# Adding expert rows in DRAM with indirect accumulating DMAs instead of storing and gathering them, and moving two batches from the rear of the schedule to its front

## The chip, the cores and the metric

The kernel runs on one core of one Trainium2 chip. The metric is the device time of one execution in microseconds (us), lower is better. Before the change it is 2026.94 us, the median of three runs (2025.95 to 2027.17).

## The reference, cut to what matters

Two transformer-like layers on 8192 tokens of width 128. The change touches only the second: a 16-head attention over sequences of 256 tokens, and beside it a mixture of 8 experts (hidden width 512) of which each token uses its best two.

```
x  = x + L0_attn(xn) + L0_ffn(xn)            # layer 0, not touched
xn = layernorm(x)
# attention: 32 sequences of 256 tokens, 16 heads of width 8
scores = (q @ k.T) / sqrt(8) * exp(-|decay| * |i - j|);  out = softmax(scores) @ v;  attn = out @ out_w.T + out_b
# experts
logits = xn @ wg.T + bg;  vals, idx = top_k(logits, 2);  weights = softmax of the two, 0 elsewhere
for e in range(8):
    g, u = xn @ Wgate[e].T, xn @ Wup[e].T
    out += (g * sigmoid(g) * u) @ Wdown[e].T * weights[:, e:e+1]
x = x + attn + out
```

## The kernel before, in words

Layer 0 and the routing come first. Routing (one block, its DVE chain from L952) finds for each token its two experts, its place in each expert's list, the two weights `w1` and `w2`, and a table with the DRAM row and the weight column of each expert tile. `y` holds the normalised tokens in SBUF.

The layer-1 block then runs 32 attention batches (n = 0 to 31, `NB`), one sequence of 256 tokens each, of 16 units (s = 0 to 15, one head each). In unit s:

- PE computes the scores of head s (L1311, two matmuls), then turns head s-2 (L1272, four transposes), then does what two tables written by hand, `SLOT_OPS` and `TILE_OPS` (L1061 to L1067), put in that unit.
- DVE multiplies by the decay and takes the row maximum (L1539).
- The maximum is subtracted, by ACT (L1387) or by POOL (L1592).
- ACT takes the exponential of the turned scores (L1380).

PE may not score head s before DVE has done head s-2, and may not turn a head before its subtraction.

`SLOT_OPS` holds, for the next batch, its transposes nT (L1232), its q and k (L1235) and v (L1239), and for the current one the products with v (pv, L1280) and what follows (oT, aT, pr). q and k are cut into three bf16 parts by ACT and DVE (units 2 to 5); SP then stores them to DRAM (L1185, one DMA of 384 KB), waits, and reads them back in stacked form (L1190, twelve DMAs of 64 KB, each into 8 partitions). This is called the stack here; batch n+1 can't begin before its stack, issued in batch n, has landed.

There are three kinds of batch. The first five (`FREE`, kind FIRST) have no expert work; ACT subtracts, and POOL is busy scattering: 2 x 64 indirect DMAs (L1612) write each token's row to its two places in `moe_x_rows`, and 8 more (L1615) write padding. The next 23 (`MB`, kind MOE, called expert batches) compute 6 tiles of 128 expert rows each: a tile's x rows are loaded (L1169, by POOL), transposed (L1263), multiplied by gate and up weights (gu, L1249), made hidden (ACT L1371, DVE L1467 and L1469), turned (hT, L1254), and multiplied by the down weights (L1259). DVE copies the tile's y and the transposed x of the tile after next out of PSUM in one operation (L1475), and SP stores y to `moe_y_rows` (L1179). POOL subtracts. The last four (`LAST`, kind GATHER) have no tiles; ACT subtracts, POOL gathers y rows from DRAM by 128 indirect DMAs (L1636), 7 pairs in flight at most, DVE multiplies each by its weight and adds it to x (L1454, L1457), 14 tiles of 128 tokens per batch, and SP stores x to the output (L1212).

```
        for op, slots in (("hT", (2, 5, 7, 10, 12, 14)), ("gu", (0, 3, 5, 8, 10, 12)), ("yx", (4, 6, 9, 11, 13, 15))):
            for i, s in enumerate(slots):
                TILE_OPS.setdefault(s, []).append((op, i))
```

"yx" is the down product of tile i together with the transpose of tile i+2's x. Every engine works through its list in order; they meet at semaphores.

## Time and profile before

| | |
|---|---|
| median of 3 runs | 2026.94 us |
| span of the profiled execution | 2026.3 us (its own time is taken as the median, 0.6 us over the span) |
| busy share of the span | PE 74%, PE weight load 53%, DVE 68%, ACT 43%, POOL 46% |
| mean granted TensorE clock | 0.876 of 2.4 GHz |
| DMA | 91.84 MB, mean 45 GB/s |
| first scores of layer 1 | 706.10 us |
| 23 expert batches | 868.9 to 1845.3 us |
| last row maximum of batch 31 (DVE, L1539) | begins at 2006.18 us |

The page gives one profiled execution. A row of a timeline has the start, the length, the engine and line, the operation, and in brackets how long the engine had been idle and who released it. Busy time of PE is modelled. Shares are means over stages with different limits, so the stages are read one by one.

### The profile page before, as it was taken

What the parts mean: (1) busy time and instruction counts of PE and PEld (TensorE: products, weight loads), DVE (VectorE), ACT (ScalarE), POOL (GpSimd) and SP (SyncE); (2) the same over time, 40 slices, a digit from 0 to 9 for tenths busy, and PEclk for the clock granted to TensorE, in tenths of its full rate; (3) what the DMA queues carried; (4) which work ended last, traced back from release to release, by engine and by line L of the source; (5) the groups of instructions that cost most, each with busy time, mean ns of one, the idle gap of its engine ahead of it and who ended that gap; (6) DMA issues with size and microseconds to landing.
All of it is one profiled execution on the core that took longest, in us unless ns stands there. A gap on an engine that the chain in (4) does not pass through costs nothing.

```text
span 2026.3 us, 39750 instructions
## 1 busy us (share of the span) xinstructions
PE 1504.3 (74%) x9869; PEld 1077.5 (53%) x9870; DVE 1382.0 (68%) x4563; ACT 865.4 (43%) x1865; POOL 937.3 (46%) x1421
## 2 busy tenths in 40 slices
PE   2548565656546177789999999999999999897665
PEld 1437344544345055456666666666666666665443
DVE  7879899999956455556665666666566566665665
ACT  2432322322223077844444444444444444445664
POOL 1433444454410577644444444444444444445776
PEclk9769777777865588989999999999999999999877
DMA  3000000000030234422233222332223332223544
GB/s 103 0 0 0 1 0 0 0 0 0 0 117 17 48 89 86 93 46 44 48 53 49 45 42 39 56 50 46 43 39 54 48 50 45 39 50 67 100 111 95
DMA packets 105319, 91.84 MB, mean 45 GB/s; under 512 B 13392, under 2 KB 92048, under 8 KB 104832
## 3 DMA queue, kind: packets, MB, share of 16 engines
q1 hardware_dynamic: 92192, 64.15, 18.3%
q0 software_dynamic: 13024, 26.70, 5.0%
q14 instruction: 85, 0.70, 0.1%
q8 instruction: 18, 0.29, 0.1%
HBM read 55.60 MB, written 35.19 MB: 45 GB/s over the span
## 4 chain that ended last, share of the span: by engine, by line
PE 36%; POOL 10%; issue 9%; DVE 8%; DMA 3%; DVEq 1%; ACT 0%; POOLq 0%; ACTq 0%
PE bank L1249 13%; POOL moe_x_rows L1612 6%; PE bank L1272 5%; PE bank L1280 5%; PE bank L1259 4%; PE bank L1311 3%; PE bank L1254 3%; DVE sc L1539 3%; DMA wum<-moe_y_rows,back 2%; DVE hh L1467 2%; POOL wgm L1636 1%; POOL wum L1636 1%; DVE qk L1434 1%; DVE rz L1496 1%; PE bank L1299 1%
## 5 line engine op out<-in xcount | busy, mean ns | idle before, releaser
L1539 DVE CUSTOM_DVE_ANT_0 sc<-bank,decay 128x256 f32<-128x256 f32 x1024 | 392.1, 421 | 390.5 <-PE bank L1311 374.5
L1592 POOL TENSOR_SCALAR sc<-sc,rmx 128x256 f32<-128x256 f32 x736 | 356.4, 494 | 484.4 <-DVE rmx L1539 482.0
L1380 ACT ACTIVATE pt<-bank 128x512 f32<-128x512 f32 x512 | 304.4, 595 | 247.3 <-PE bank L1272 232.8
L1272 PE MATMUL bank<-ident,sc 128*128 128x128 f32 x2048 | 323.8, 282 | 13.5 <-ACT sc L1387 13.5
L1272 PEld LDWEIGHTS bank<-ident,sc 128*128 128x128 f32 x2048 | 249.7, 145 | 32.1 <-ACT sc L1387 23.8
L1311 PE MATMUL bank<-kst,qst 96*128 96x256 bf16 x1024 | 204.7, 282 | 44.0 <-DMA kst<-qk_parts 37.8
L1311 PEld LDWEIGHTS bank<-kst,qst 96*128 96x128 bf16 x1024 | 99.4, 101 | 154.2 <-issue 112.5
L1371 ACT ACTIVATE hh<-bank 128x512 f32<-128x512 f32 x138 | 82.6, 599 | 221.5 <-PE bank L1249 221.5
L1280 PE MATMUL bank<-pt,va 128*32 128x256 f32 x2048 | 141.7, 395 | 39.0 <-DVE qk L1434 26.3
L1249 PE MATMUL bank<-wgm,yx 128*128 x276 | 155.7, 647 | 18.4 <-issue 8.6
L1387 ACT ACTIVATE sc<-sc,rmx 128x256 f32<-128x256 f32 x288 | 130.1, 501 | 74.9 <-DVE rmx L1539 73.6
L1259 PE MATMUL bank<-wdm,hT 128*128 x1104 | 149.8, 279 | 0.0
L1612 POOL DMA_INDIRECT moe_x_rows<-y,slot x128 | 124.8, 975 | 43.6 <-issue 43.6
L1249 PE MATMUL bank<-wum,yx 128*128 x276 | 144.8, 607 | 0.0
L1259 PEld LDWEIGHTS bank<-wdm,hT 128*128 128x128 f32 x1104 | 133.9, 191 | 11.7 <-issue 9.5
L784 PE MATMUL bank<-ident,hq 128*128 128x128 f32 (+1 forms) x192 | 46.1, 429 | 93.1 <-POOL hq L614 93.1
L1169 POOL DMA_DIRECT2D xr<-moe_x_rows x143 | 82.4, 576 | 61.7 <-issue 60.4
L772 PE MATMUL bank<-wgu,xqT 128*128 128x352 f32 x256 | 104.7, 575 | 4.5 <-ACT xqT L728 4.5
L614 POOL TENSOR_TENSOR hq<-qh_t,qh_scale 128x704 f32<-128x704 f32 x32 | 53.0, 1673 | 115.9 <-DVE qh_t L605 115.9
L1280 PEld LDWEIGHTS bank<-pt,va 128*32 128x32 f32 x2048 | 55.0, 111 | 87.9 <-ACT pt L1380 29.2
L1469 DVE SCALAR_TENSOR_TENSOR hh<-hh,bank 128x512 f32<-128x512 f32 x138 | 94.8, 687 | 4.8
L1467 DVE SCALAR_TENSOR_TENSOR hh<-hh,bank 128x512 f32<-128x512 f32 x138 | 94.2, 683 | 0.0
(258 smaller groups left out, 2776.5 us busy)
## 6 DMA issues: line engine op xcount, KB each, us to landing
qk_parts<-qkp SPq DMA_DIRECT2D x33, 384.0 KB
qst<-qk_parts SPq DMA_DIRECT2D x198, 64.0 KB
kst<-qk_parts SPq DMA_DIRECT2D x198, 64.0 KB
xr<-moe_x_rows POOLq DMA_DIRECT2D x143, 64.0 KB, 2.1
moe_y_rows<-yx SPq DMA_DIRECT2D x138, 64.0 KB, 4.0
out_dram<-x SPq DMA_DIRECT2D x4, 896.0 KB
wgm<-in_w_gate_t_dram SPq DMA_DIRECT2D x1, 2048.0 KB, 9.4
wum<-in_w_up_t_dram SPq DMA_DIRECT2D x1, 2048.0 KB, 13.8
```

The costliest lines, as they stand in the source:

```text
L772: mm = pe.matmul(bank[4 * j + 2 * k + g][:, 0:FI], xqT[j][:, k * P:(k + 1) * P], wgu[:, g * FI:(g + 1) * FI], start=True, stop=True)
L1249: mm = pe.matmul(b[:, :], yx[(i - 2) % TPB][:, D:2 * D], w[:, bass.ds(col, HID)], start=True, stop=True)
L1259: mm = pe.matmul(G_BANK[:, 0:D], hT[:, c * P:(c + 1) * P], wdm[:, bass.ds(col + c * D, D)], start=(c == 0), stop=(c == HC - 1))
L1272: mm = pe.transpose(T_BANK[u % 2][:, c * S + i * P:c * S + (i + 1) * P], sc[u % 4][:, i * S + c * P:i * S + (c + 1) * P], ident[:, :])
L1280: mm = pe.matmul(misc[i * VW:(i + 1) * VW, 0:S], va[j][:, (c * H1 + g * HG + i) * VW:(c * H1 + g * HG + i + 1) * VW], pt[(g % 2) * HG + i] ...
L1311: mm = pe.matmul(S_BANK[s % 2][:, i * S:(i + 1) * S], qst[j][:, s * S + i * P:s * S + (i + 1) * P], kst[j][:, s * S:(s + 1) * S], start=Tr ...
L1380: act.activation(pt[u % (2 * HG)][:, :], T_BANK[u % 2][:, :], ACT.Exp, scale=-1.0).then_inc(exped, 1)
L1387: ins = act.activation(sc[s % 4][:, i * S:(i + 1) * S], sc[s % 4][:, i * S:(i + 1) * S], ACT.Identity, scale=-1.0, bias=rmx[:, q:q + 1])
L1467: dve.scalar_tensor_tensor(hh[:, :], hh[:, :], 1.0, g_bank(i, j)[:, :], ALU.add, ALU.mult).then_inc(h_half, 1)
L1539: ins = dve.tensor_tensor_reduce(sc[s % 4][:, i * S:(i + 1) * S], S_BANK[s % 2][:, i * S:(i + 1) * S], decay[:, i * S:(i + 1) * S], 1.0, - ...
L1592: ins = pool.tensor_scalar(sc[s % 4][:, i * S:(i + 1) * S], sc[s % 4][:, i * S:(i + 1) * S], -1.0, rmx[:, q:q + 1], ALU.mult, ALU.add)
L1612: pool.indirect_dma_start(x_rows[:, :], bass.IndirectOffsetOnAxis(ap=s[:, t:t + 1], axis=0), y[:, t * D:(t + 1) * D], None).then_inc(scatt ...
```

## The change

Rows of `moe_x_rows` grow from 128 to 130 numbers (`RW`): the last two are the token's own row number in a new DRAM tensor `moe_acc` and its weight for this expert. So the scatter (still 136 indirect DMAs) runs in two rounds: all 64 with the first weight, a wait until they have landed, a POOL copy of the second weights into the rows, and the 64 of the second round. `moe_acc` (4.26 MB, one row per token and some padding) is zeroed in the routing block by one DMA.

In an expert batch ACT takes both halves of "yx" out of PSUM: a copy of the next x (`xT`) and a copy of y scaled by the weight that came with the row (`yw`). POOL adds the tile to `moe_acc` by an indirect DMA that accumulates, two units after the product, each after the one before has landed. SP loads the x rows, now six buffers ahead. The stores of y, the gathers and the DVE additions of the rear are gone. When the last tile is added, SP reads `moe_acc` into the place of the gate and up weights in eight DMAs of 512 KB; DVE adds the eight parts to x, seven of them in the odd units of batch 31 and one at the very end, and SP stores them in eight DMAs behind its last stack. Routing no longer computes where each y row lies.

There are seven front batches and two rear ones. In the front ACT subtracts one half of a head and DVE the other; in expert and rear batches POOL subtracts both. Each half has its own semaphore. The zeroing of the stack buffers moves from POOL to ACT (kst) and DVE (qst).

```diff
-y = sb("y", [P, (NT + 4) * D])
+RW = D + 2
+y = sb("y", [P, (NT + 4) * RW])
...
-LAST = (NB - MB) // 4 * 2
+LAST = 2
 FREE = NB - MB - LAST
...
-x_rows = nc.dram_tensor("moe_x_rows", [DUMMY + P, D], F32).ap()
-y_rows = nc.dram_tensor("moe_y_rows", [TPB * MB * P, D], F32).ap()
+x_rows = nc.dram_tensor("moe_x_rows", [DUMMY + P, RW], F32).ap()
+y_tiles = y[:, :].rearrange("p (t w) -> p t w", w=RW)
+acc_rows = nc.dram_tensor("moe_acc", [P * (NT + 1), D], F32).ap()
...
+        sp.dma_start(acc_rows.rearrange("(p t) d -> p t d", p=P),
+                     zero_tile[:, 0:D].unsqueeze(1).broadcast_to((P, NT + 1, D))).then_inc(acc_zeroed, 16)
...
-        then(dve.tensor_tensor(w2[:, :], w2[:, :], w1[:, :], ALU.mult))
+        then(dve.tensor_tensor(w2[:, :], w2[:, :], w1[:, :], ALU.mult),
+             dve.tensor_copy(y_tiles[:, 0:NT, D + 1], w1[:, :]))
...
-        then(dve.tensor_tensor(cnt[:, :], src[:, :], tl[:, :], ALU.subtract))
-        then(dve.tensor_scalar(cnt[:, :], cnt[:, :], float(P), None, ALU.mult))
-        then(dve.tensor_tensor(cnt[:, :], cnt[:, :], ebase[:, :], ALU.subtract))
-        then(dve.tensor_tensor(by_e(rows[:, :]), by_e(rows[:, :]), over_t(cnt[:, :]), ALU.add))
-        for oh, slot in ((oh1, back1), (oh2, back2)):
-            then(dve.tensor_tensor(oh[:, :], oh[:, :], rows[:, :], ALU.mult))
-            then(dve.tensor_reduce(slotf[:, :], by_e(oh[:, :]), X, ALU.add))
-            then(dve.tensor_copy(slot[:, :], slotf[:, :]))
...
-                    sp.wait_ge(yx_copied, t + 3)
+                    sp.wait_ge(y_added, (t + 1) * 16)
                     sp.sem_inc(sp_passed, 1)
-                    store_rows(i, t)
-            if kind == GATHER:
-                t = (n - NB + LAST) * GPB
-                store_out(t, t + GPB)
-        def store_out(t, end):
-            sp.wait_ge(added2, end)
-            sp.dma_start(out[t * P:end * P, :].rearrange("(t p) d -> p t d", p=P),
-                         x[:, t * D:end * D].rearrange("p (t d) -> p t d", d=D)).then_inc(out_done, 16)
-        for i in range(TPB):
-            sp.sem_inc(y_out[i], 16)
+                    load_rows(sp, i, t + NX)
...
+        def first_loads():
+            sp.wait_ge(scattered, (2 * NT + NE) * 16)
+            for i in range(NX):
+                load_rows(sp, i, i)
+        def load_acc():
+            sp.wait_ge(y_added, TPB * MB * 16)
+            for c in range(8):
+                sp.dma_start(acc_part[c], acc_rows.rearrange("(p t) d -> p (t d)", p=P)[:, c * CT * D:(c + 1) * CT * D])\
+                  .then_inc(acc_in[c], 16)
+        def store_out(c):
+            sp.wait_ge(acc_added, c + 1)
+            sp.dma_start(out[c * CT * P:(c + 1) * CT * P, :].rearrange("(t p) d -> p t d", p=P),
+                         x[:, c * CT * D:(c + 1) * CT * D].rearrange("p (t d) -> p t d", d=D)).then_inc(out_done, 16)
         sp.wait_ge(stack_zeroed, 4)
         stack(0, 0)
-        batches(sp, body, lambda: None, lambda: None, unroll=True)
-        store_out(NT - 2 * LAST, NT)
-        sp.wait_ge(out_done, (LAST + 1) * 16)
-        for i in range(TPB):
-            sp.wait_ge(y_out[i], MB * 16 + 16)
+        batches(sp, body, first_loads, load_acc)
+        for c in range(8):
+            store_out(c)
...
-                pe.wait_ge(yx_copied, t + 1)
+                pe.wait_ge(xT_copied, t + 1)
+                pe.wait_ge(y_weighted, t + 1)
                 for b, w in ((G_BANK, wgm), (U_BANK, wum)):
-                    mm = pe.matmul(b[:, :], yx[(i - 2) % TPB][:, D:2 * D], w[:, bass.ds(col, HID)], start=True, stop=True)
+                    mm = pe.matmul(b[:, :], xT[i % NY][:, :], w[:, bass.ds(col, HID)], start=True, stop=True)
...
-            pe.wait_ge(subbed, n * UNITS + s - LAG + 1 + EARLY)
             pe.wait_ge(exped, n * UNITS + s - LAG - 1 + EARLY)
             for i in range(QT):
+                pe.wait_ge(subbed[i], n * UNITS + s - LAG + 1 + EARLY)
...
         def subtract(n, s):
             act.wait_ge(scored_max, n * UNITS + s + 1 + EARLY)
-            for i in range(QT):
-                q = (s % 4) * QT + i
-                ins = act.activation(sc[s % 4][:, i * S:(i + 1) * S], sc[s % 4][:, i * S:(i + 1) * S],
-                                     ACT.Identity, scale=-1.0, bias=rmx[:, q:q + 1])
-            ins.then_inc(subbed, 1)
+            q = (s % 4) * QT + 1
+            act.activation(sc[s % 4][:, S:2 * S], sc[s % 4][:, S:2 * S], ACT.Identity, scale=-1.0,
+                           bias=rmx[:, q:q + 1]).then_inc(subbed[1], 1)
+        def rows_out(n, i):
+            t = tile(n, i)
+            act.wait_ge(yx_full, t + 3)
+            act.activation(xT[(i + 2) % NY][:, :], g_bank(i, 0)[:, D:2 * D], ACT.Copy).then_inc(xT_copied, 1)
+            if not (isinstance(t, int) and t < NY):
+                act.wait_ge(y_added, (t + 1 - NY) * 16)
+            act.activation(yw[i % NY][:, :], g_bank(i, 0)[:, 0:D], ACT.Copy,
+                           scale=xr[i][:, D + 1:D + 2]).then_inc(y_weighted, 1)
+        def first_tiles():
+            for i in range(2):
+                act.wait_ge(yx_full, i + 1)
+                act.activation(xT[i][:, :], g_bank(i, FREE)[:, D:2 * D], ACT.Copy).then_inc(xT_copied, 1)
+        def last_tile():
+            rows_out(NB - LAST - 1, TPB - 1)
...
+                    elif op == "yx" and (s or not (isinstance(n, int) and n == FREE)):
+                        rows_out(n if s else n - 1, i)
                 if s >= LAG or not first:
                     exp(n, s)
-                if not tiles:
+                if kind == FIRST:
...
+        for st in kst:
+            act.activation(st[:, :].bitcast(F32), zero_tile[0:KZ, 0:1].broadcast_to((KZ, H1 * S // 2)),
+                           ACT.Copy).then_inc(stack_zeroed, 1)
...
-        def combine(t, place, count):
-            dve.wait_ge(gathered[place], count)
-            dve.sem_inc(dve_passed, 1)
-            v = x[:, bass.ds(t * D, D)]
-            dve.scalar_tensor_tensor(v, g1[place], w1[:, bass.ds(t, 1)], v, ALU.mult, ALU.add).then_inc(added1, 1)
-            dve.wait_ge(added1, t + 1)
-            dve.sem_inc(dve_passed, 1)
-            dve.scalar_tensor_tensor(v, g2[place], w2[:, bass.ds(t, 1)], v, ALU.mult, ALU.add).then_inc(added2, 1)
+        def add_acc(c):
+            dve.wait_ge(acc_in[c], 16)
+            v = x[:, c * CT * D:(c + 1) * CT * D]
+            dve.tensor_tensor(v, v, acc_part[c], ALU.add).then_inc(acc_added, 1)
+        def subtract(n, s):
+            dve.wait_ge(max_first, n * UNITS + s + 1)
+            q = (s % 4) * QT
+            dve.tensor_scalar(sc[s % 4][:, 0:S], sc[s % 4][:, 0:S], -1.0, rmx[:, q:q + 1], ALU.mult,
+                              ALU.add).then_inc(subbed[0], 1)
...
-        def yx_copy(n, i, j):
-            dve.wait_ge(yx_full, tile(n, i) + 3)
-            dve.wait_ge(y_out[i], (n - FREE) * 16 + 16)
-            dve.tensor_copy(yx[i][:, :], g_bank(i, j)[:, 0:2 * D]).then_inc(yx_copied, 1)
...
-                ins.then_inc(scored_max, 1)
+                    ins.then_inc((max_first, scored_max)[i], 1)
+                if kind == FIRST:
+                    subtract(n, s)
...
-                if kind == GATHER and s >= UNITS - GPB:
-                    k = s - (UNITS - GPB)
-                    combine((n - NB + LAST) * GPB + k, k % GB, (n - NB + LAST) * 64 + (k // GB + 1) * 32)
...
+                if kind == GATHER and n == NB - 1 and s % 2 == 1 and s < 15:
+                    add_acc(s // 2)
...
+        for st in qst:
+            dve.memset(st[:, :].bitcast(U32), 0).then_inc(stack_zeroed, 1)
...
+        def body(n, kind):
+            for s in range(UNITS):
+                pool.wait_ge(scored_max, n * UNITS + s + 1 + EARLY)
+                pool.sem_inc(pool_passed, 1)
+                for i in range(QT):
+                    q = (s % 4) * QT + i
+                    pool.tensor_scalar(sc[s % 4][:, i * S:(i + 1) * S], sc[s % 4][:, i * S:(i + 1) * S],
+                                       -1.0, rmx[:, q:q + 1], ALU.mult, ALU.add).then_inc(subbed[i], 1)
+                if kind == MOE:
+                    for op, i in TILE_OPS.get((s - 2) % UNITS, []):
+                        if op == "yx" and (s >= 2 or not (isinstance(n, int) and n == FREE)):
+                            add_rows(n if s >= 2 else n - 1, i)
+        def add_rows(n, i):
+            t = tile(n, i)
+            pool.wait_ge(y_weighted, t + 3)
+            if not (isinstance(t, int) and t == 0):
+                pool.wait_ge(y_added, t * 16)
             pool.sem_inc(pool_passed, 1)
-            load_rows(pool, (i + 2) % NX, tile(n, i) + 2 + NX)
-        for st in (*qst, *kst):
-            pool.memset(st[:, :].bitcast(U32), 0).then_inc(stack_zeroed, 1)
+            pool.indirect_dma_start(acc_rows[:, :], bass.IndirectOffsetOnAxis(ap=xr[i][:, D:D + 1].bitcast(U32), axis=0),
+                                    yw[i % NY][:, :], None, compute_op=ALU.add).then_inc(y_added, 16)
+        def scatter(t, slot):
+            pool.indirect_dma_start(x_rows[:, :], bass.IndirectOffsetOnAxis(ap=slot[:, t:t + 1], axis=0),
+                                    y[:, t * RW:(t + 1) * RW], None).then_inc(scattered, 16)
         for t in range(NT):
-            for s in (slot1, slot2):
-                pool.indirect_dma_start(x_rows[:, :], bass.IndirectOffsetOnAxis(ap=s[:, t:t + 1], axis=0),
-                                        y[:, t * D:(t + 1) * D], None).then_inc(scattered, 16)
+            scatter(t, slot1)
+        pool.wait_ge(scattered, NT * 16)
+        pool.tensor_copy(y_tiles[:, 0:NT, D + 1], w2[:, :]).then_inc(w_switched, 1)
+        pool.wait_ge(w_switched, 1)
+        for t in range(NT):
+            scatter(t, slot2)
         for e in range(NE):
             pool.indirect_dma_start(x_rows[:, :], bass.IndirectOffsetOnAxis(ap=padrow_i[:, e:e + 1], axis=0),
                                     zero_tile, None).then_inc(scattered, 16)
-        pool.wait_ge(subbed, FREE * UNITS + EARLY)
-        pool.wait_ge(scattered, (2 * NT + NE) * 16)
-        for i in range(NX):
-            load_rows(pool, i, i)
-        for i in range(2):
-            pool.wait_ge(yx_full, i + 1)
-            load_rows(pool, i, i + NX)
-        body(FREE, FREE % 2, MOE)
+        for i in range(QT):
+            pool.wait_ge(subbed[i], FREE * UNITS + EARLY)
+        body(FREE, MOE)
         with pool.Fori(0, (MB - 1) // 2) as it:
             for j in range(2):
-                body(it * 2 + FREE + 1 + j, (FREE + 1 + j) % 2, MOE)
-        for i in range(NX):
-            pool.wait_ge(x_in[i], (2 * MB + 1 + (i < 2)) * 16)
-        for i in range(TPB):
-            pool.wait_ge(y_out[i], MB * 16 + 16)
-        for t in range(NT):
-            if t >= GB:
-                pool.wait_ge(added2, t - GB + 1)
-            for g, s in ((g1, back1), (g2, back2)):
-                pool.indirect_dma_start(g[t % GB], None, y_rows[:, :],
-                                        bass.IndirectOffsetOnAxis(ap=s[:, t:t + 1], axis=0)).then_inc(gathered[t % GB], 16)
+                body(it * 2 + FREE + 1 + j, MOE)
+        add_rows(NB - LAST - 1, TPB - 1)
+        for n in range(NB - LAST, NB):
+            body(n, GATHER)
```

POOL in the first expert batch, from the subtraction of unit 5 on (sc is the scores' tile, xr a tile's x rows, m_yx PE's signal that "yx" is done), before:

```order
L1592 TENSOR_SCALAR sc<-sc,rmx 128x256 [waits m_scored_max]
L1592 TENSOR_SCALAR sc<-sc,rmx 128x256
L1168 TENSOR_LOAD table [waits m_yx]
L1168 ISA x2
L1169 ISA
L1169 DMA xr<-moe_x_rows 128x128
L1592 TENSOR_SCALAR sc<-sc,rmx 128x256 [waits m_scored_max]
L1592 TENSOR_SCALAR sc<-sc,rmx 128x256
```

And now, from the subtraction of unit 6 to that of unit 9 (m_y_weighted is ACT's signal, m_y_added that of the add before):

```order
L1602 TENSOR_SCALAR sc<-sc,rmx 128x256 [waits m_scored_max]
L1602 TENSOR_SCALAR sc<-sc,rmx 128x256
L1616 DMA moe_acc<-yw,xr 8320x128 [waits m_y_weighted]
L1602 TENSOR_SCALAR sc<-sc,rmx 128x256 [waits m_scored_max]
L1602 TENSOR_SCALAR sc<-sc,rmx 128x256
L1602 TENSOR_SCALAR sc<-sc,rmx 128x256 [waits m_scored_max]
L1602 TENSOR_SCALAR sc<-sc,rmx 128x256
L1616 DMA moe_acc<-yw,xr 8320x128 [waits m_y_weighted,m_y_added]
L1602 TENSOR_SCALAR sc<-sc,rmx 128x256 [waits m_scored_max]
```

A load that waited for PE alone has become an accumulating DMA that, from the second tile on, waits for the landing of the one before, with the next subtraction behind it.

SP behind the loop of expert batches, now, up to the first reads of the stack for batch 31 (before, the row of qk_parts stood first):

```order
L1154 COMPARE_AND_BRANCH
L1213 DMA wgm<-moe_acc 128x1024 [waits m_y_added]
L1213 DMA wgm<-moe_acc 128x1024 x3
L1213 DMA wum<-moe_acc 128x1024 x4
L1184 DMA qk_parts<-qkp 128x1536 [waits m_scores,m_parts]
L1189 DMA qst<-qk_parts 8x16x256 [waits m_parts_out]
```

The eight reads of `moe_acc` stand ahead of the stack of batch 31 on the same queue.

## Rows read from the trace of the kernel before

**Rows 1.** Busy time by stage: window, its length, engines, clock, DMA share, GB/s.
```profile
671.68:676.34 4.66, 0.00 (x0) 0.00 (x0) 4.35 (x10) 0.00 (x0) 0.00 (x0) 0.50 0.00 0
706.70:868.90 162.20, 113.38 (x890) 77.61 (x889) 83.91 (x396) 118.79 (x276) 116.89 (x122) 0.87 0.41 86
868.90:1845.30 976.40, 905.24 (x6580) 636.84 (x6579) 610.79 (x2254) 463.25 (x828) 435.23 (x873) 0.99 0.28 47
1845.30:1891.40 46.10, 27.09 (x186) 18.78 (x184) 25.46 (x108) 23.93 (x54) 33.82 (x37) 0.78 0.37 75
1891.40:1967.30 75.90, 48.87 (x370) 31.28 (x368) 49.33 (x212) 49.84 (x113) 55.85 (x58) 0.87 0.51 106
1967.30:2026.30 59.00, 32.19 (x216) 20.78 (x216) 33.78 (x137) 27.63 (x62) 36.92 (x39) 0.71 0.46 105
```

**Rows 2.** Timeline of SP and PE in the front: stack issues and batch starts.
```profile
768.54 0.60 PE L1311 MATMUL bank<-kst,qst 96*128 96x256 bf16 x2 [3.58 <-DMA kst<-qk_parts]
781.47 0.34 SPq L1185 DMA_DIRECT2D qk_parts<-qkp  x1
799.36 0.60 PE L1311 MATMUL bank<-kst,qst 96*128 96x256 bf16 x2 [3.60 <-DMA kst<-qk_parts]
```

**Rows 3.** Timeline of POOL and PE where the front ends.
```profile
865.43 0.59 POOL L1169 DMA_DIRECT2D xr<-moe_x_rows  x1 [2.89 <-issue]
867.49 0.47 PE L1333 MATMUL bank<-ident,xr 128*128 128x128 f32 x1 [9.75 <-DMA xr<-moe_x_rows]
```

**Rows 4.** Who waited for whom in the rear, from 1845.3 on.
```profile
DVE x L1454 <- DMA wum<-moe_y_rows,back: 29.6, 11, 4.6
```

**Rows 5.** Timeline of an expert batch: SP, then POOL and PE.
```profile
926.25 0.33 SPq L1185 DMA_DIRECT2D qk_parts<-qkp  x1
928.89 0.93 POOL L1592 TENSOR_SCALAR sc<-sc,rmx 128x256 f32<-128x256 f32 x2 [1.10 <-DVE rmx L1539]
933.78 0.94 POOL L1592 TENSOR_SCALAR sc<-sc,rmx 128x256 f32<-128x256 f32 x2
936.49 0.94 POOL L1592 TENSOR_SCALAR sc<-sc,rmx 128x256 f32<-128x256 f32 x2 [1.76 <-DVE rmx L1539]
940.74 0.60 PE L1272 MATMUL bank<-ident,sc 128*128 128x128 f32 x4
```

**Rows 6.** DMA issues beside a stack: KB each, us to landing (1056 to 1061, 1958 to 1959.5).
```profile
xr<-moe_x_rows POOLq DMA_DIRECT2D x1, 64.0 KB, 10.8
wgm<-moe_y_rows,back POOLq DMA_INDIRECT x1, 4.1
wum<-moe_y_rows,back POOLq DMA_INDIRECT x1, 9.4
```

**Rows 7.** Stretches: a stack under the scatter, behind a stack, weights in, output out.
```profile
785.00:797.00 12.00, 9.01 (x82) 5.52 (x80) 7.67 (x40) 11.48 (x28) 9.10 (x10) 1.00 0.71 99
942.00:943.00 1.00, 1.00 (x12) 0.96 (x10) 0.96 (x2) 0.00 (x0) 0.88 (x2) 1.00 0.00 0
594.00:610.00 16.00, 13.75 (x66) 13.75 (x67) 7.92 (x32) 7.27 (x24) 0.00 (x0) 0.50 0.96 394
1972.00:1975.00 3.00, 2.56 (x8) 1.70 (x7) 0.78 (x4) 2.44 (x6) 2.34 (x3) 0.50 1.03 285
```

**Rows 8.** Timeline of POOL at the layer's start, and of DVE at its end.
```profile
680.32 3.69 POOL L1608 MEMSET kst<- 96x2048 uint32 x2
...
2015.59 0.42 DVE L1505 TENSOR_TENSOR x<-x,bank 128x256 f32<-128x256 f32 x1 [2.47 <-PE bank L1299]
```

**Rows 9.** Groups by line and shape: count, busy us, mean ns, idle before.
```profile
L1475 DVE COPY yx<-bank 128x256 f32<-128x256 f32 x138 | 58.3, 423 | 14.3 <-PE bank L1263 14.3
L743 ACT ACTIVATE hqT<-bank 96x128 f32<-96x128 f32 x64 | 17.5, 273 | 0.0
L1027 DVE TENSOR_TENSOR past<-past,tl 128x1152 f32<-128x1152 f32 x1 | 1.3, 1349 | 0.0
L1612 POOL DMA_INDIRECT moe_x_rows<-y,slot x128 | 124.8, 975 | 43.6 <-issue 43.6
```

## What the change does to the time, predicted before it was run

> **What bounds the kernel now.** I read first the chain of waits, which runs over PE nearly all through the expert batches and over the gathers behind them, then the windows by stage, then the timelines where stages meet. The windows [rows 1] cut layer 1 into four parts. The five front batches take 162.2 us with PE busy for 113.4: something else paces them. The 23 expert batches take 976.4 us, 42.45 each, with PE busy for 905.2 at a granted clock of 0.99, so PE paces them. The four rear batches and the end take 46.1 + 75.9 + 59.0 = 181.0 us, 45 each, although they do less than an expert batch.
>
> A front batch is paced by its stack [rows 2]. Batch n begins scoring at 768.54, its parts are ready and SP issues the stack at 781.47 (12.9 us later), and the next batch, having waited 3.6 us for it, begins at 799.36: 17.9 us of DMA, a period of 30.8. Behind an expert batch's stack, issued at 926.25 [rows 5], the DMA engines are quiet from 942 on [rows 7], so a stack that the scatter doesn't share takes 15.5.
>
> Where the front ends, PE idles 9.75 us for the first x rows, which POOL can load only at 865.4, when the scatter has landed [rows 3]. In the rear DVE waits 29.6 us for gathers [rows 4], and what is queued behind it (the maxima, thus the scores) waits too.
>
> **The change part by part** (the windows and the sum are in the profiled execution's own time; that run is counted as the median, 0.6 us over its span).
>
> *Routing.* The ten DVE operations of the window 671.68 to 676.34 go, on the block's critical engine: -4.7. A small copy comes: +0.2. The DMA that zeroes `moe_acc` moves 4.26 MB; at 285 GB/s, as output leaves [rows 7], it takes 15 us behind the weights, which end at 610, and DVE works until about 672. To reach past it it would have to run under 70 GB/s. **-4.5**.
>
> *Start of layer 1.* POOL's four memsets take 3.54 + 3.69 us [rows 8]; now ACT does two and DVE two. Both lie ahead of the first q and k. No row has ACT's; from 0.27 us for 128 numbers [rows 9] up to four times the 0.6 of a 512-wide copy, two cost 3 to 5 us, and ACT was not needed for the first 4 us. The copy of the normalised tokens on DVE runs beside POOL's memsets no more. Between -2 and +3; I take **0**.
>
> *Front.* Two more batches. ACT does one subtraction of 0.5 us less per unit, DVE one more. No row has the half on DVE; by the copy of the same size out of PSUM [rows 9] it is at most 0.42, and DVE is busy only 83.9 of 162.2 us, so it has room. But the period is the stack plus the way to it, in which ACT and DVE hand q and k to each other; ACT's relief (up to -1.5) and DVE's load (up to +1.5) cancel there: 0. The scatter starts 7.2 us earlier in the block and needs 136 x 1.32 us (from 124.8 + 43.6 us for 128 [rows 9]) plus one landing, some 3 us by POOL's wait of 2.89 behind it [rows 3]. It ends near 855, while the front now ends past 900: the 9.75 us go, and the last two stacks run without it. From the first scores at 706.1 (701.6 now): 5 x 30.9 = 154.5, one period of 12.9 + 15.5 = 28.4, and 28.4 + 1.4 for the last with its two transposes. 212.7 against 162.8 us: **+49.9**. Rows of 520 in place of 512 bytes leave -0 to +5.
>
> *Expert batches.* PE's work is the same. DVE loses 6 copies of 0.42 us a batch and ACT gets 12 of about 0.27 [rows 9]: 3.2 us more on an engine busy 463.3 of 976.4. ACT's two together take 0.1 longer than the one on DVE, before a gu that comes a unit later: 0 to +0.5 a batch. The y stores go. SP's loads are six tiles ahead, so a stack in front of them in SP's queue (10.8 us for a load beside one [rows 6]) is covered.
>
> The new wait is POOL's: each add waits for the landing of the one before, and behind it stand subtractions. The first two adds of a batch fall beside the stack. With L the time from the issue of an add to its landing: the first is issued at 928.89 + 0.93 = 929.8 [rows 5], the second would be at 934.7, and the subtraction behind it was due at 936.49. It begins at 929.8 + L + 1.3 if L is long. PE turns that head at 940.74, so it must begin by 939.8: PE doesn't see it as long as L is under **8.7 us**. No row shows an accumulating DMA. The nearest are two gathers beside a stack, 4.1 and 9.4 us, and a load, 10.8 [rows 6]; these gathers stood behind others issued every 1.3 us, while the adds come singly. Against a gather the add reads its destination too. I take L = 7, between them, so **0**; the ends are 4 (0) and 12.5 (+3.8 a batch, +87).
>
> In the Trainium skill, "DMA: Bandwidth & Descriptors" (SWDGE vs HWDGE vs iDMA) says that software-made descriptors of GpSimd and hardware-made ones sit in different queues of each DMA engine, served in turn. That speaks for the gathers' rows rather than the load's, and the scatter's 99 GB/s under a stack [rows 7] agrees. "Collectives: The Full Stack" (the bandwidth ceiling) says that an adding transfer needs two source reads per chunk; by it L would be nearer the upper end.
>
> *Rear.* Batch 30 begins at once, its stack long there. No gathers, no stalls: 16 units without ACT's subtraction run in about 25 us. But the last add lands about 5 us into it, and then 4.19 MB of `moe_acc` come ahead of the next stack: 10.6 us at 394 GB/s [rows 7], until about +16. The stack, ready at +11.5, gets through at about **+31.5**, when batch 31 starts. Batch 31: its (useless) stack is issued at +12.9 and read until +28.4; behind it seven stores of 0.52 MB at 285 GB/s take 12.9 us, the eighth 1.8, and the end 0.8: **+43.9**. By computing: DVE has 16.8 us of its own work (83.9 over five [rows 1]) and 7 additions of 1.2 (1.35 us for 1152 numbers [rows 9]), 25.2, with the waits of a start at half clock about 28; from the last maximum (2006.18, in the table) to the added attention it is 9.8 as before (2015.59 + 0.42 [rows 8]), then one addition 1.3 and one store 3.9: 43. The two ends nearly meet. 31.5 + 43.9 = 75.4 against 181.0: **-105.6**. Bounds: no delay of the stack by the reads and stores beside it, -112; both slower by half, -90.
>
> The sum: -4.5 + 49.9 + 0 - 105.6 = **-60.2 us**, to 1966.7, say **1967 us**, 3.0% less.
>
> **The rivals.**
>
> *A, a slower one: the adds hold POOL.* If an add beside a stack lands only when the stack has been read, L is what is left of it plus its own time; issued 3.6 us into it, that is 12.5 or more. POOL stands at the second add, the subtraction is late by L - 5.4, PE by L - 8.7, in each of 23 batches. It decides from L = 8.7 + 60/23 = 11.3 on. For it: the load's 10.8 us, the destination that has to be read. Against it: the gather of 4.1. At 12.5: 1967 + 87 = 2054. In between (L = 8.7 to 11.3) it only eats the gain: at 10, +30, 1997.
>
> *B, the expert batches get shorter.* DVE lost 2.5 us a batch, and PE idles 71 us in them. If a third of that hung on DVE, 1943. For it: every score waits for a maximum of DVE. Against it: DVE is busy only 610.8 of 976.4 us [rows 1], and ahead of the old copy it was DVE that waited for PE, 14.3 us [rows 9].
>
> *C, the end is not bound by the queue.* If reads and stores slip in beside the stack, batch 31 starts at +27, and computing ends it: 1962.
>
> **How the numbers follow.** The forecast's own case has 0.60, with 1950 to 1988 as its range (start, front, an expert batch 0.5 us off, rear). A in between 0.14, A slower 0.09, B 0.10, C 0.07. A change under 0.2% is about what these measurements can't tell from none; all but the slower A lies clearly below: faster 0.90, same 0.01, slower 0.09. The range for 8 in 10, 1944 to 2006, takes in most of B and the nearer half of A.
>
> **What would show it.** First expert scores near 914 us, with no wait for x rows; seven front batches of 31, the last two near 28. Expert batches of 42.4 with POOL waiting for adds beside the stack but PE not waiting for POOL; if PE waits for the subtraction in unit 11, A holds, and the adds' landing tells L. In the rear, PE waiting about 5 us for the stack of batch 31 behind the reads of `moe_acc`, and the last store bound by those before it. It is wrong if expert batches are off by over 1 us each, or if the rear takes over 90 us.

## The result, and the profile after

| | before | after |
|---|---|---|
| median of the runs, us | 2027.06 (2025.95 to 2027.81, 4 runs) | 2092.42 (2081.56 to 2093.47, 4 runs) |
| profiled execution, us | 2026.94 | 2092.07 (span 2090.2) |
| first scores of layer 1 | 706.1 | 699.3 |
| front: batches, us | 5, 162.8 | 7, 215.0 |
| expert batches: us, each | 976.4, 42.45 | 1090.9, 47.43 |
| rear and end: batches, us | 4, 181.0 | 2, 41.0 + 44.0 |

The changed kernel is slower: ratio 1.0312, 95% interval 1.0289 to 1.0336. 1967 us was forecast. In the two profiled spans the part up to the first scores gives 6.8 us, the front costs 52.2, the expert batches cost 114.5 and the rear gives 96.0: together +63.9, the whole difference of the spans. The forecast had the same terms, with the expert batches at 0. (The windows of [rows 1] begin 0.6 us behind the first scores at 706.10, which is why the front has 162.8 us here.)

The windows of the changed kernel by stage answer [rows 1]: window, its length, PE, PEld, DVE, ACT and POOL busy, granted clock, DMA share, GB/s. The last but one is a stretch of 6 us inside one expert batch, the last one is 22 expert batches together.

```profile
699.30:914.30 215.00, 153.57 (x1258) 111.04 (x1259) 146.63 (x669) 129.40 (x276) 110.48 (x115) 0.88 0.42 77
914.30:2005.20 1090.90, 937.60 (x6579) 668.23 (x6578) 566.01 (x2116) 534.26 (x1104) 574.93 (x871) 0.95 0.32 42
2005.20:2046.20 41.00, 22.29 (x186) 14.95 (x184) 16.46 (x80) 13.21 (x26) 19.31 (x36) 0.85 0.56 140
2046.20:2090.20 44.00, 27.77 (x216) 17.92 (x216) 26.64 (x91) 14.76 (x28) 22.40 (x32) 0.85 0.55 123
...
1041.40:1047.40 6.00, 5.98 (x26) 5.50 (x27) 1.21 (x6) 2.11 (x5) 4.58 (x8) 0.50 0.27 32
...
930.90:1976.20 1045.30, 897.34 (x6293) 639.78 (x6292) 541.43 (x2024) 511.19 (x1057) 553.42 (x837) 0.95 0.32 42
```

In the expert batches PE has the 6579 matmuls that it had before (6580), and is busy with them 32.4 us longer, at a granted clock of 0.95 in place of 0.99. The other 82 us stand in the table of waits of the same stretch (waiting engine, line, releaser: us in all, times, longest):

```profile
POOL moe_acc L1616 <- DVE rmx L1548: 131.3, 16, 8.4
PE bank L1278 <- POOL sc L1602: 82.0, 23, 4.7
POOL moe_acc L1616 <- DMA moe_acc<-yw,xr: 48.5, 6, 9.1
```

PE waits once in each of the 23 batches, 3.6 us in the mean, for a subtraction of POOL. POOL waits ahead of an add (L1616). Most of that is put down to DVE's maximum of L1548, but an add waits for no maximum, only for ACT's signal and for the add before it. The next view shows which. The changed kernel's timeline, first one expert batch, then the end of the front, then the rear (start, us, engine, line, operation, in brackets the idle time before it and what ended it):

```profile
1022.56 0.33 SPq L1184 DMA_DIRECT2D qk_parts<-qkp  x1
1026.64 1.57 POOL L1616 DMA_INDIRECT moe_acc<-yw,xr  x1 [0.15 <-issue]
1028.41 0.93 POOL L1602 TENSOR_SCALAR sc<-sc,rmx 128x256 f32<-128x256 f32 x2 [0.21 <-DVE rmx L1548]
1029.95 0.94 POOL L1602 TENSOR_SCALAR sc<-sc,rmx 128x256 f32<-128x256 f32 x2 [0.60 <-DVE rmx L1548]
1039.17 1.57 POOL L1616 DMA_INDIRECT moe_acc<-yw,xr  x1 [8.29 <-DVE rmx L1548]
1040.22 3.27 POOL L1602 TENSOR_SCALAR sc<-sc,rmx 128x256 f32<-128x256 f32 x6
1041.42 1.09 PE L1278 MATMUL bank<-ident,sc 128*128 128x128 f32 x4 [3.74 <-POOL sc L1602]
...
854.42 0.96 POOL L1631 DMA_INDIRECT moe_x_rows<-y,padrow_i  x1 [0.30 <-issue]
864.29 0.35 SPq L1184 DMA_DIRECT2D qk_parts<-qkp  x1
882.15 0.60 PE L1317 MATMUL bank<-kst,qst 96*128 96x256 bf16 x2 [5.48 <-DMA kst<-qk_parts]
913.82 0.70 PE L1339 MATMUL bank<-ident,xr 128*128 128x128 f32 x2 [6.72 <-DMA xr<-moe_x_rows]
...
2010.46 1.57 POOL L1616 DMA_INDIRECT moe_acc<-yw,xr  x1 [2.48 <-DVE rmx L1548]
2012.71 0.41 PE L1278 MATMUL bank<-ident,sc 128*128 128x128 f32 x2 [4.33 <-POOL sc L1602]
2015.31 1.77 SPq L1213 DMA_DIRECT2D wgm<-moe_acc  x4
2017.12 2.11 SPq L1213 DMA_DIRECT2D wum<-moe_acc  x4
2020.42 0.32 SPq L1184 DMA_DIRECT2D qk_parts<-qkp  x1
2046.23 0.61 PE L1317 MATMUL bank<-kst,qst 96*128 96x256 bf16 x2 [13.63 <-DMA kst<-qk_parts]
```

The first add of the batch goes out 4.1 us behind the stack, at 1026.64 [rows 5 have the same place: stack 926.25, POOL 928.89]. POOL makes two subtractions and stands for 8.29 us, until 1039.17, at the second add, which waits for the landing of the first. So POOL goes on 12.5 us after it issued the first add; the landing itself is recorded at 11.8 us (the median of all 23 batches is 11.7):

```profile
moe_acc<-yw,xr POOLq DMA_INDIRECT x1, 11.8
```

Behind it six half subtractions are late together, and the turn of PE that needs the first of them starts at 1041.42, 3.74 late. For the next 6 us the granted clock is 0.50, PE's lower level of 1.2 GHz, and PE is busy for all of it with 26 matmuls. This is one of the longer such stretches, and some stalls have none behind them. From 930 to 1900 us the clock stands at 0.50 for 92 us in all; in the kernel before it does for 17 us from 930 to the end of the expert batches.

### The profile page after: what moved, and what is told of

It is laid out like the page before. It is cut to its first block and busy times, and to the rows that moved or that the text cites. A ratio compares the mean times of both kernels' runs of the same rounds, so it can differ in the third digit from the quotient of the medians.

```text
span 2090.2 us, 39323 instructions
## 1 busy us (share of the span) xinstructions
PE 1510.9 (72%) x9869; PEld 1097.6 (53%) x9870; DVE 1331.4 (64%) x4408; ACT 876.8 (42%) x1969; POOL 983.1 (47%) x1350
## 5 line engine op out<-in xcount | busy, mean ns | idle before, releaser
L1548 DVE CUSTOM_DVE_ANT_0 sc<-bank,decay 128x256 f32<-128x256 f32 x1024 | 392.8, 421 | 534.4 <-PE bank L1317 513.9
L1602 POOL TENSOR_SCALAR sc<-sc,rmx 128x256 f32<-128x256 f32 x800 | 428.4, 659 | 383.4 <-DVE rmx L1548 382.2
L1278 PE MATMUL bank<-ident,sc 128*128 128x128 f32 x2048 | 334.4, 286 | 89.4 <-POOL sc L1602 88.9
L1616 POOL DMA_INDIRECT moe_acc<-yw,xr x138 | 222.4, 1612 | 219.6 <-DVE rmx L1548 133.8
L1255 PE MATMUL bank<-wgm,xT 128*128 x276 | 152.3, 634 | 21.1 <-issue 20.9
L1265 PE MATMUL bank<-wdm,hT 128*128 x1104 | 163.7, 296 | 0.0
L1286 PE MATMUL bank<-pt,va 128*32 128x256 f32 x2048 | 137.9, 387 | 30.6 <-DVE qk L1459 24.0
L1265 PEld LDWEIGHTS bank<-wdm,hT 128*128 128x128 f32 x1104 | 147.6, 208 | 11.7 <-issue 9.5
L1255 PE MATMUL bank<-wum,xT 128*128 x276 | 144.2, 604 | 0.0
L783 PEld LDWEIGHTS bank<-ident,hq 128*128 128x128 f32 (+1 forms) x192 | 34.9, 209 | 108.5 <-POOL hq L613 101.8
```

The lines of the kernel that those rows point to most:

```text
L1255: mm = pe.matmul(b[:, :], xT[i % NY][:, :], w[:, bass.ds(col, HID)], start=True, stop=True)
L1265: mm = pe.matmul(G_BANK[:, 0:D], hT[:, c * P:(c + 1) * P], wdm[:, bass.ds(col + c * D, D)], start=(c == 0), stop=(c == HC - 1))
L1278: mm = pe.transpose(T_BANK[u % 2][:, c * S + i * P:c * S + (i + 1) * P], sc[u % 4][:, i * S + c * P:i * S + (c + 1) * P], ident[:, :])
L1286: mm = pe.matmul(misc[i * VW:(i + 1) * VW, 0:S], va[j][:, (c * H1 + g * HG + i) * VW:(c * H1 + g * HG + i + 1) * VW], pt[(g % 2) * HG + i] ...
L1548: ins = dve.tensor_tensor_reduce(sc[s % 4][:, i * S:(i + 1) * S], S_BANK[s % 2][:, i * S:(i + 1) * S], decay[:, i * S:(i + 1) * S], 1.0, - ...
L1602: pool.tensor_scalar(sc[s % 4][:, i * S:(i + 1) * S], sc[s % 4][:, i * S:(i + 1) * S], -1.0, rmx[:, q:q + 1], ALU.mult, ALU.add).then_inc( ...
```

## The experiments

Three explanations stood to be told apart. H: POOL stands at the second add because the first lands only when the stack has been read, and PE pays. R1: the batches are longer because ACT and POOL have more to do in them. R2: it is the add, with its read of the destination, that is slow. The edits are given in short form. All medians below are of 4 runs where no other count is given, and each ratio is to runs of the kernel before on the same chip. To compare batches I take a stretch that is the same in each kernel, 22 expert batches from one issue of a stack to another, with 6293 or 6294 matmuls (before: 934.2 us, 42.46 a batch, PE busy 864.97; after: 1045.3 us, 47.51 and 897.34, the last line of the windows above). Each figure a batch is of one profiled execution. How far it can be trusted shows where the expert batches have the same code: 47.51 and 47.52 in the changed kernel and e5, but 42.80, 42.51, 42.81, 42.81 and 42.46 in e7 to e11, at granted clocks of 0.99 to 1.00. So differences under 0.35 us a batch show nothing.

| kernel | us | 22 batches | a batch |
|---|---|---|---|
| before | 2027 | 934.2 | 42.46 |
| after | 2092.4 | 1045.3 | 47.51 |
| e1, two adds later | 2022.0 | 975.7 | 44.35 |
| e2, two sums | 2012.4 | 952.8 | 43.31 |
| e3, write in place of add | 1991.3 | 948.4 | 43.11 |
| e4, small stacks | 1991.7 | 949.3 | 43.15 |
| e6, adds spaced out | 2002.6 | 956.0 | 43.45 |
| e7, and weight folded in | 1988.0 | 941.6 | 42.80 |
| e8, and the rear | 1965.7 | 935.2 | 42.51 |

### Two adds later (e1)

```
-   for op, i in TILE_OPS.get((s - 2) % UNITS, []): ... add_rows(.., i)   # units 6, 8, 11, 13, 15, 1
+   ADD_AT = {6: 0, 11: 1, 12: 2, 13: 3, 15: 4, 1: 5}
```

> Edit: POOL issues the second and third add of an expert batch behind the subtractions of units 11 and 12 in place of 8 and 11; the number of adds, their order and the wait of each for the landing of the one before stay. Theory H (POOL stands at the second add until the first has landed, the subtractions behind it come late, TensorE waits 3.6 us a batch for them and then runs some microseconds at 1.2 GHz): the first add has 13 us to land before anything stands behind it, expert batches fall from 47.4 to 42.4 to 43.0 us, the granted clock of that stretch from 0.95 back to 0.99, total 1975 to 1990 us. Theory R1 (the batches are longer because ACT and POOL have more to do in them: two copies of ACT instead of one of DVE, adds of 1.57 us): batches stay at 47 us, total 2085 to 2095. Theory R2 (the read-modify-write of the add itself is slow) makes the same forecast as H here.

Measured: 2022.01 us (10 runs), ratio 0.9981 (0.9972 to 0.9991). 70 us come back, not the 102 to 117 forecast. The waits of that kernel from 930 to 1880:

```profile
POOL moe_acc L1616 <- DMA moe_acc<-yw,xr: 52.1, 37, 1.7
PE bank L1279 <- POOL sc L1603: 25.0, 21, 1.8
```

POOL no longer stands beside the stack, but the adds crowded behind it wait up to 1.7 us for the one before and then take 1.57 us to issue, and PE waits 1.2 us a batch for what is behind them. H holds in kind; R1's 47 us a batch is excluded.

### Two sums (e2)

```
+   sums = [moe_acc0, moe_acc1]; add of tile i goes to sums[i % 2]
-   pool.wait_ge(y_added, t * 16)
+   pool.wait_ge(y_added[i % 2], ((n - FREE) * NY + i // 2) * 16)
```

> Edit: two sums in DRAM, one for even and one for odd tiles; an add waits only for the landing of the one before the last; places of the adds unchanged. At the end both sums are read (8.4 MB instead of 4.2) and DVE makes 16 additions of 1.2 us instead of 8. Theory H: the second add is issued at once, the third finds the first landed, expert batches 42.4 to 43.0 us; the rear becomes longer by 10 us of reading and up to 9 us of additions: total 1988 to 2005 us. Theory R1: expert batches stay at 47 us, total 2100 to 2112.

Measured: 2012.38 us, ratio 0.994 (0.9923 to 0.9957). The batches are at 43.31 us:

```profile
931.40:1884.20 952.80, 873.18 (x6293) 611.82 (x6292) 539.53 (x2024) 513.52 (x1057) 556.35 (x837) 0.99 0.37 46
```

No instruction left the expert batches, and the places of the adds are the same. One wait was loosened, and 4.2 of the 5.05 us a batch went. That is H, and it leaves at most 0.85 to R1. The total is 7 us over the forecast, which is what 0.3 us a batch above my upper end of 43.0 makes in 23.

### Write in place of add (e3)

```
-   ..., None, compute_op=ALU.add).then_inc(y_added, 16)
+   ..., None).then_inc(y_added, 16)
```

> Edit: the indirect DMA to the sum writes instead of adding (each row keeps the last of its two contributions, so the sum is left out); everything else, the waits too, as in the changed kernel. Theory H (what delays the landing is the stack being read beside it, for a write as much as for an add): the first transfer of a batch still lands about 12 us after its issue, POOL's issue may take under 1.57 us (the scatter has 0.97), expert batches 46.5 to 47.5, total 2075 to 2095 us. Theory R2 (the add has to read its destination, and that read stands behind the stack): a write lands 4 to 8 us after its issue, expert batches 42.4 to 43, total 1975 to 1990.

Measured: 1991.33 us, ratio 0.9832 (0.9815 to 0.9848). H's forecast for this run (2075 to 2095) was wrong. The timeline of the write, in a batch whose stack is issued at 1058.59:

```profile
1062.67 1.02 POOL L1616 DMA_INDIRECT moe_acc<-yw,xr  x1 [0.15 <-issue]
...
1072.83 1.01 POOL L1616 DMA_INDIRECT moe_acc<-yw,xr  x1 [5.92 <-DMA moe_acc<-yw,xr]
...
1074.52 0.80 PE L1278 MATMUL bank<-ident,sc 128*128 128x128 f32 x4 [0.87 <-POOL sc L1602]
```

POOL goes on 10.2 us after it issued the write, where the add took 12.5. The landing itself is recorded at 9.4 us, where the add had 11.8. Then the waits from 930 to 1880, the 22 batches, and the 6 us behind the stall:

```profile
moe_acc<-yw,xr POOLq DMA_INDIRECT x1, 9.4
PE bank L1278 <- POOL sc L1602: 16.6, 22, 1.4
929.00:1877.40 948.40, 865.28 (x6293) 607.64 (x6292) 540.85 (x2024) 511.10 (x1057) 478.86 (x837) 0.99 0.29 46
1076.00:1082.00 6.00, 6.00 (x48) 4.61 (x51) 3.26 (x13) 3.64 (x9) 3.67 (x8) 1.00 0.16 30
```

The write is slow too, and POOL stands 5.92 us, but PE waits only 0.75 us a batch in place of 3.6, and its busy time is that of the kernel before. The clock stands at 0.50 for 14 us in place of 92. So both are needed for the loss: the stack beside, which makes any such transfer long, and what an add has over a write. That is 2.4 us more to the landing and 0.55 us more for POOL to issue the second one (1.57 against 1.02), and it carries the wait over what the other engines can absorb. This run changed the two together.

The table of DMA issues has the landing without regard to the place (median, us), first of the changed kernel, then of this one:

```profile
moe_acc<-yw,xr POOLq DMA_INDIRECT x138, 3.4
```

```profile
moe_acc<-yw,xr POOLq DMA_INDIRECT x138, 2.5
```

By these medians an add takes 0.9 us longer to land than a write; most of the 138 have no stack beside them. "Collectives: The Full Stack" (the bandwidth ceiling) in the Trainium skill, with its two source reads for an adding transfer, points the way that these rows go.

### Small stacks (e4)

```
-   dst[...]                 <- parts_dram[...][part, s]
+   dst[...][:, 0:heads]     <- parts_dram[...][part, s][:, 0:heads]     # heads = 1 in expert batches
```

> Edit: in the expert batches each of the twelve reads of the stack brings one head of sixteen (4 KB in place of 64 KB); the other heads keep their old content, so the attention of these batches is left out in part. Adds, waits and places as in the changed kernel. Theory H: without the reads the first add lands 3 to 4 us after its issue, POOL stands at the second add for nothing or under 1 us, expert batches 42.0 to 42.6, total 1970 to 1985 us. A slow add (R2) or more work on ACT and POOL (R1) would leave 46 to 47.5 a batch and 2060 to 2095.

Measured: 1991.68 us (2 runs), ratio 0.9829 (0.981 to 0.9849); windows of the 22 batches:

```profile
930.30:1879.60 949.30, 872.00 (x6293) 611.36 (x6292) 539.51 (x2024) 512.81 (x1057) 555.45 (x837) 0.99 0.17 29
```

The add is the same, the wait is the same, the places are the same. With nearly all of the stack's reads gone the first add lands 3.3 us after its issue (median of 23), and 4.36 us a batch go. R2 by itself falls: without a stack beside it the add isn't slow enough to hold POOL at all. At 43.15 a batch, 0.7 us are left over before, against the 42.0 to 42.6 that I expected, and e2, e3 and e6 leave nearly the same. The total is over the forecast 1970 to 1985 too.

### The adds spaced out (e6), and the weight folded in (e7)

```
+   ADD_AT = {6: 0, 11: 1, 13: 2, 15: 3, 1: 4, 3: 5}                # e6 and e7
-   hh = (hh * 0.5) * U                                             # e7, DVE
+   hh = (hh * xr[i][:, D + 1]) * U          # half the row's weight
-   ACT: xT <- bank[:, D:2D];  yw <- bank[:, 0:D] * weight
+   ACT: yx <- bank[:, 0:2D]
```

> Edit: POOL's six adds of an expert batch come behind the subtractions of units 6, 11, 13, 15 and 1 and 3 of the next batch (in the changed kernel 6, 8, 11, 13, 15, 1): none is less than two units behind another, five units lie behind the one that is issued beside the stack. One sum, every add waits for the landing of the one before. Theory H: what is left in the kernel with the later adds (43.8 us a batch against 41.7 with two sums) are waits of 1.4 us for the landing of an add issued one unit before plus 1.6 us for the next issue; without them batches of 41.7 and, at the loop's turn, 44 to 45.5; total 1992 to 2003 us (the last add and with it the end come up to 5 us later). Rival (an add costs PE its 1.6 us on POOL wherever it stands): 43.8 a batch, total 2018 to 2028.

> Edit: the spaced adds, and the weight is no longer applied by ACT as the rows leave PSUM but by the DVE product that makes the hidden row (its constant 0.5 becomes half the weight of the row), so that ACT makes one copy of 256 numbers of output and next input together, where the changed kernel has two of 128. Theory: the 0.5 us a batch that two copies in a row cost ahead of the gate and up product come back: batches of 41.1 to 41.3 us, 10 to 14 us less than the kernel with the spaced adds alone, 1979 to 1991 us. Rival (the 0.5 us come from something else, the longer way of an x row through SP or the DMA traffic): same time as with the spaced adds alone within 3 us.

Measured: e6 2002.59 us, ratio 0.9874 (0.9857 to 0.989); e7 1988.01 us, ratio 0.9804 (0.9788 to 0.9821). Both totals are inside their forecasts. Spacing brings e1's 44.35 to 43.45 with no other edit, and the waits of PE for POOL go from the list. So PE pays little or nothing for the 1.57 us of an add on POOL if its predecessor has landed. Folding brings 0.65 a batch more, 14.4 us in the 22, and the medians differ by 14.6, with no run of e6 as fast as the slowest of e7. The waits of PE ahead of the gate and up product, first in e6, then in e7, from 930 to 1880, fall by 10 us, and its busy time falls from 878.4 to 867.3 us at a granted clock of 0.99 in place of 0.98:

```profile
PE bank L1256 <- issue: 28.9, 76, 0.7
PE bank L1254 <- issue: 18.6, 51, 0.7
```

The groups of ACT's copies show what changed ahead of that product, first in the changed kernel, then in e7 (count, busy us, mean ns):

```profile
L1402 ACT ACTIVATE yw<-bank,xr 128x128 f32<-128x128 f32 x137 | 49.5, 361 | 0.0
L1399 ACT ACTIVATE xT<-bank 128x128 f32<-128x128 f32 x137 | 38.0, 277 | 87.6 <-PE bank L1269 85.2
```

```profile
L1400 ACT ACTIVATE yx<-bank 128x256 f32<-128x256 f32 x138 | 52.9, 383 | 81.5 <-PE bank L1268 78.9 <-DMA moe_acc<-yx,xr 2.5
```

Two copies take 638 ns, one of the double width 383, and the next gate and up product waits for the last of them. So R1 was right for some 0.65 of the 5.05 us. That the copies cost it, rather than the rest of e7's edit, is argued from these rows.

### The rear (e5, e8, e9, e11)

```
-   batches(sp, body, first_loads, load_acc)
+   batches(sp, body, first_loads, lambda: None)
+   if kind == GATHER and n == NB - 2:  load_acc()     # behind stack(n + 1)
+   if kind == GATHER and n == NB - 1:  return         # no stack that nobody reads
```

e5 is the changed kernel with this alone. e8 has it on top of e7, with the subtractions of the two rear batches shared between POOL and ACT; e9 is e8 without that sharing, and e11 is e8 with the reads ahead of the stack again.

> Edit, at the end alone: SP issues the eight reads of the sum behind the stack of the last batch in place of ahead of it, and the stack that nobody reads, issued in the last batch, goes. Expert batches stay at 47.4 us. Theory Q (in the changed kernel the 4.2 MB of reads stand ahead of that stack and make the last batch start late, 41.0 us after the one before): the last batch starts 29 to 33 us after the one before, its own length stays 43 to 45 us, total 2079 to 2084 us. Rival (the late start hides work that then comes late anyway, the additions and the stores): the last batch starts earlier but takes 50 us or more, total 2088 to 2093.

> Edit: spaced adds, folded weight, reads of the sum behind the stack of the last batch, no unread stack, and in the two rear batches ACT makes the second half of each subtraction, POOL the first. Theory Q: the last batch starts 29 to 33 us after the one before and, with POOL's half alone beside DVE's long additions, takes 38 to 44 us: 14 to 20 us less than the kernel with spaced adds and folded weight, total 1962 to 1975 us. Rival (the end is bound by additions and stores behind late reads): 5 us less or nothing, 1978 to 1990.

> Edit: the best version so far (spaced adds, folded weight, reads of the sum behind the last stack) without its fourth part: in the two rear batches POOL makes both halves of each subtraction again. If DVE's additions of 1.2 us slow POOL's subtractions beside them (2.0 us for two in the changed kernel's last batch against 0.94), the last batch takes 40.5 to 42 us instead of 38.8 and the total is 2 to 4 us above 1965.7: 1967 to 1970. Rival: the split gave nothing, the same time within 1 us.

> Edit: the best version so far with the reads of the sum ahead of the last stack again, as in the changed kernel (the unread stack stays out). Theory Q: the last batch starts 40 to 42 us after the one before instead of 33.5, since the reads go out when the last add has landed, some 12 us into the batch, and the stack comes through behind them; its own length 38 to 39: total 6 to 9 us above 1965.7, 1972 to 1975. Rival (the unread stack beside the stores was what cost, not the reads): within 2 us of 1965.7.

Measured: e5 2077.51 us, ratio 1.0248 (1.0231 to 1.0265), 15 us less than the changed kernel and 1.5 us under the forecast. e8 1965.69 us (1965.02 to 1972.26), ratio 0.9709 (0.9689 to 0.973), as forecast: it beats both kernels. e9 1969.57 us, ratio 0.971 (0.9694 to 0.9727), which can't be told from e8. The total is inside its forecast, but the last batch takes 39.2 us, not the 40.5 to 42 that was expected, so the sharing is worth some 0.4 us there. e11 1980.23 us, ratio 0.977 (0.9753 to 0.9786). The stages of e8 (22 expert batches, batch 30, batch 31 to the end):

```profile
930.60:1865.80 935.20, 859.09 (x6294) 605.53 (x6293) 548.03 (x2024) 493.63 (x925) 552.32 (x838) 1.00 0.37 47
1891.49:1924.94 33.45, 20.01 (x186) 14.19 (x184) 16.69 (x80) 19.02 (x41) 13.33 (x21) 0.89 0.59 79
1924.94:1963.70 38.76, 26.04 (x216) 17.66 (x216) 26.28 (x91) 20.50 (x44) 14.56 (x16) 0.90 0.58 193
```

In e5 the last batch begins 34.9 us after the one before (2004.72 to 2039.63) in place of 41.0, and takes 40.6 in place of 44.0: Q's mechanism, with the start later than its 29 to 33 and the last batch shorter than its 43 to 45. The 3.4 us in the last batch are those of the unread stack: from e7, which has it, to e11, which hasn't and reads ahead as e7 does, the last batch falls from 43.9 to 40.1 us, and the sharing that e11 has besides is worth 0.4. e11's timeline shows what the reads' place costs:

```profile
1905.92 1.75 SPq L1215 DMA_DIRECT2D wgm<-moe_acc  x4
1907.71 2.18 SPq L1215 DMA_DIRECT2D wum<-moe_acc  x4
1910.09 0.43 SPq L1184 DMA_DIRECT2D qk_parts<-qkp  x1
...
1938.02 0.61 PE L1318 MATMUL bank<-kst,qst 96*128 96x256 bf16 x2 [22.19 <-DMA kst<-qk_parts]
```

SP itself stands in front of the reads until the last add has landed, 13.6 us into batch 30 (its first scores are at 1892.34), and issues the stack 17.8 us into it; in e8 that is 13.9. The stack then takes 27.9 us until PE starts on it, with the reads ahead of it, 19.5 in e8. Together 45.7 against 33.45 for batch 30, where the forecast was 40 to 42: it had the reads go out some 12 us into the batch, and too little for SP's issues of them and for the stack behind. That costs 14.5 us between the medians, or some 12 by the ratios (the two ran on different chips), where I had expected 6 to 9.

### Five and four (e10)

```
-   LAST = 2
+   LAST = 4
```

> Edit: the best version so far with the old division, five front batches and four rear ones. Theory S (a batch without experts takes as long behind them as ahead of them, since its stack of 12.9 + 17.9 us paces it in both places): the front is 61.4 us shorter but waits 8 to 10 us for the first x rows, because the scatter ends at 855; the rear is 62 to 65 us longer: total 1973 to 1980 us. Rival (rear batches are cheap once nothing is gathered in them, 27 us as by their computing): 1960 to 1966, the division as it was would have been as good.

Measured: 1980.79 us, ratio 0.977 (0.9754 to 0.9786), 15 us over e8 by the medians and some 12 by the ratios; 0.8 us over its forecast. Starts of the rear batches behind the first:

```profile
1880.35 0.61 PE L1320 MATMUL bank<-kst,qst 96*128 96x256 bf16 x2 [6.73 <-DMA kst<-qk_parts]
...
1910.95 0.61 PE L1320 MATMUL bank<-kst,qst 96*128 96x256 bf16 x2 [6.41 <-DMA kst<-qk_parts]
...
1942.41 0.61 PE L1320 MATMUL bank<-kst,qst 96*128 96x256 bf16 x2 [7.20 <-DMA kst<-qk_parts]
```

and of its waits, the one at the first x rows:

```profile
PE bank L1342 <- DMA xr<-moe_x_rows: 17.8, 2, 17.0
```

Theory S holds: a rear batch takes 30.6 and 31.5 us, a front batch 29 to 31. The wait for the first x rows was expected at 8 to 10. What the division 7 and 2 brings is cover for the scatter: with five front batches PE stands 17.0 us for the first x rows, with seven 6.7 (in e9 as in the changed kernel). The profiled executions of e9 and e10, whose expert batches take the same time, differ by 10.3 us too (1972.1 and 1982.5).

## Why the prediction was wrong, step by step

- *Routing and start* (-4.5 and 0): right. The first scores come 6.8 us earlier (706.10 and 699.33), but 2.1 us of that were there before the routing operations that go: the same operation of the routing begins at 667.04 before and at 664.92 after. Most of these 2.1 us arise before 171 us, in layer 0, which the change doesn't touch. What is left is 4.7.

```profile
667.04 1.35 DVE L1027 TENSOR_TENSOR past<-past,tl 128x1152 f32<-128x1152 f32 x1
664.92 1.35 DVE L1038 TENSOR_TENSOR past<-past,tl 128x1152 f32<-128x1152 f32 x1
```

- *Front* (212.7): measured 215.0. The last two batches were to be 28.4 and 29.8 us, since their stacks no longer share with the scatter. They are 30.3 and 32.1. The scatter's last issue is at 854.42; the stack issued at 864.29 has nothing beside it and still lets PE start only at 882.15, 17.9 us later, like those under the scatter [rows 2]. The step that failed took quiet DMA engines at 942 [rows 7] for the time at which PE can start. "No wait for x rows" was wrong as well: 6.72 us, but that wait takes the place of one for a stack. The first expert scores come at 914.30, as forecast, by luck: the front began 2.3 us earlier than forecast and lasted 2.3 us longer.
- *Expert batches* (0): this is the step that failed. The working up to it stood: place of the adds, the one subtraction of unit 11 that PE needs, and what it would look like. The value L = 7 us was wrong: the landing is recorded at 11.8 and POOL goes on at 12.5, the upper end. I had taken a value between three rows [rows 6] that look scattered, 4.1, 9.4 and 10.8. Counted from the issue of the stack beside them, the two long ones aren't scattered: the load was issued at 1058.75 and landed at 1069.6, 17.6 us after its stack's issue at 1052.0; the gather was issued at 1958.68 and landed at 1968.1, 19.3 us after its stack's at 1948.8, within a microsecond of PE's own start on that stack (1967.45). They landed when the stack was through. The 4.1 is not a safe row: that gather and the one of 9.4 are the two of one pair, and each adds 16 to the same semaphore (L1636). So the first 16 can come from both, and the trace can't tell when either landed before the pair did. The add lands 15.9 us after the stack's issue, when the stack's packets are nearly done: the DMA share is 0.64 from 1038 to 1039 and 0.10 in the microsecond behind. So L was in the main not a property of the transfer but what was left of the stack, though the write of e3 lands 13.5 us after the stack's issue, with the stack still running (DMA share 0.65 from 1073 to 1074). That is rival A in all but its wording "only when the stack has been read", and I gave it 0.09 although the two safe rows spoke for it.
- *The two queues served in turn* (the Trainium skill, "DMA: Bandwidth & Descriptors", SWDGE vs HWDGE vs iDMA), which I took as speaking for a short L: e3's write, made by POOL, takes 9.4 us to its landing beside the stack and 2.5 by the median of all. The 99 GB/s of [rows 7] are of the scatter and the stack together, so they say nothing on either. The rows don't bear out that a queue of its own spares a transfer from the wait here.
- *The threshold of 8.7 us and the price behind it.* With POOL going on at 12.5 the formula gives PE a wait of 3.8; measured 3.57 in the mean of 23. At e3's 10.2 it gives 1.5; measured 0.87 in the batch shown and 0.75 in the mean, and nothing in the length of the batch (43.11 against e4's 43.15 with hardly a stack). So the slack is some 9.3 us where POOL's issue is a write's. The wait grows as the formula says: from e3 to the changed kernel by 2.8 us, for about 2.4 of landing and 0.55 of issue, a term that the formula held fixed at 1.3. But the batch grows by 4.40. 1.46 of these are PE's own work at a lower clock (897.34 less 865.28, over 22). The formula had the wait and not what follows it.
- *Rival A's price* was 3.8 x 23 = 87. It came to 4.40 x 23 = 101 by the write's comparison. The ACT copies, 0 to 0.5 a batch in the working and counted as nothing, are some 0.65 x 23 = 15. Together 116, for the 114.5 measured.
- *Rear* (75.4): measured 85.0. The last batch is right, 44.0 for 43.9. Batch 30 takes 41.0 instead of 31.5. The last add was to land 5 us into it, and the reads go out 10.1 us into it (2015.31): POOL's standing at adds reaches into this batch too (2.48 us at 2010.46, and PE behind it 4.33). The stack was to be ready at 11.5 and is issued at 15.2, behind SP's issues of the reads, and PE starts 25.8 us after that. So 5.1 of the 9.5 us are the late last add, and 4.4 the way from the reads to PE's start, 30.9 us instead of 26.5.
- *Rival B* (shorter expert batches from DVE's relief) and *C* (an end not bound by the queue) did not come.

The range was too narrow because the two unknowns that had no row, L and what a stall costs beyond itself, were held by a value in the middle. With L's upper end in the range, 2054 would have been inside it, and the measured 2092 still outside by the clock's part, the copies and the rear.

## What to carry to other kernels

An engine that waits for a transfer stops everything queued behind it, so the price of a wait is set by when the transfer lands. Here the transfers of 64 KB looked at beside the bulk one landed 13.5 to 19.3 us after the bulk one's issue, whenever they had been issued themselves. Look up landings relative to the bulk transfer's issue, not to their own. Put such waits where nothing is due behind them: five places in a table of six numbers, moved, were worth 90 us here, with the same adds and the same waits. And ask for every new wait on the path what the granted clock does after it.

## What the runs showed of the hardware

- An indirect add takes POOL 1.57 us to issue, a write by the same path 1.02. It lands in 3.4 us against 2.5 by the median of a kernel, and in 11.8 against 9.4 when issued 4 us behind a stack of 384 KB out and twelve times 64 KB in. POOL goes on 0.7 to 0.8 us after the landing (12.5 and 10.2).
- In the batches shown, the granted clock was 0.50 for the 6 us behind a stall of PE of 3.7 us, and stayed at 1.00 behind one of 0.87 (the stretch 1076 to 1082 of e3).
- A stack takes 17.9 us from its issue to PE's start under the scatter [rows 2] and 17.9 without it (864.29 to 882.15), though DMA engines fell quiet some 16 us after a stack's issue.
- In all these kernels, before included, expert batches alternate: 41.1 us and then 43 to 45 in the kernel before (stacks issued at 1010.9, 1052.0 and 1096.7). The loop's body holds two batches, which fits, but the cause wasn't looked into.
